# Reading every context block already transposed from HBM in an eight-core perceiver kernel

### What does this kernel compute?

```python
def reference(x, ctx_768, mask_BxS2_bk0, ...):
    x = x + _L0_xattn_ref(_layernorm(x, axis=-1), ctx_768, mask_BxS2_bk0, W_q, W_k, W_v, W_o, b_o)
    x = x + _L0_attn_ref(_layernorm(x, axis=-1), Wq, Wkv, Wo)
    x = x + _L0_ffn_ref(_layernorm(x, axis=-1), w_gate, w_up, w_down)
    return x

def _L0_xattn_ref(x, context, mask, W_q, W_k, W_v, W_o, b_o):
    # x [8, 128, 512], context [8, 2048, 384], 8 heads of 64
    q = (x @ W_q).reshape(b, n, HEADS, DIM_HEAD)
    k = (context @ W_k).reshape(b, j, HEADS, DIM_HEAD)
    v = (context @ W_v).reshape(b, j, HEADS, DIM_HEAD)
    sim = jnp.einsum('bihd,bjhd->bhij', q, k) * scale
    sim = jnp.where(mask[:, None, None, :], sim, max_neg)
    attn = jax.nn.softmax(sim, axis=-1)
    out = jnp.einsum('bhij,bjhd->bihd', attn, v).reshape(b, n, INNER)
    return out @ W_o + b_o
```

### What was edited?

Every block now comes transposed from HBM beside the plain one: `ctx_t` holds all 32 blocks. The transposes on TensorE and their two PSUM banks are gone; the scores use four banks instead of two. The ring of transposed blocks has four slots instead of two, the high parts three instead of two, and the ring of plain context six instead of eight. The scores take the low part of the context behind the six products with the high part. The first loads come in another order, and GpSimd's low part no longer waits for the transposes.

```diff
--- before.py
+++ after.py
@@ -30,7 +30,7 @@
 KT = QK // P
 STEPS = B * NQ
 LAG_T, LAG_V = 3, 4
-RAW, PROBS = 8, 5
+RAW, TURNED, HIGHS, PROBS = 6, 4, 3, 5
 PIECES = 8
 PIECE = D * F // P // PIECES
 
@@ -93,12 +93,11 @@
             return nc.alloc_sbuf_tensor_at(name, [P, *dims], dt, offset=BASE + int(1024 * kib))
 
 
-        ctxT_hi = at("ctxT_hi", 0, 2, CK, QK, dt=F32R)
-        ctxT_lo = at("ctxT_lo", 12, CK, QK, dt=F32R)
-        ctxT_raw = at("ctxT_raw", 18, 2, CK, QK)
-        ctxT_odd_lo = at("ctxT_odd_lo", 18, 2, CK, QK, dt=F32R)
-        ctx_raw = at("ctx_raw", 30, RAW, KT, CD)
-        ctx_lo = at("ctx_lo", 30, RAW, KT, CD, dt=F32R)
+        ctxT_hi = at("ctxT_hi", 0, HIGHS, CK, QK, dt=F32R)
+        ctxT_raw = at("ctxT_raw", 18, TURNED, CK, QK)
+        ctxT_lo = at("ctxT_lo", 18, TURNED, CK, QK, dt=F32R)
+        ctx_raw = at("ctx_raw", 42, RAW, KT, CD)
+        ctx_lo = at("ctx_lo", 42, RAW, KT, CD, dt=F32R)
         ctx_hi = at("ctx_hi", 78, 2, KT, CD, dt=F32R)
         probs = at("probs", 90, PROBS, QK)
         pT_hi = at("pT_hi", 100, QK, dt=F32R)
@@ -155,7 +154,7 @@
 
         bank = [es.enter_context(nc.psum_tensor(f"bank{i}", [P, 512], F32)) for i in range(8)]
         bank_b = [b[:, :].bitcast(BF16) for b in bank]
-        score_bank, ctxT_bank, pT_bank = bank[0:2], bank[2:4], bank[4:6]
+        score_bank, pT_bank = bank[0:4], bank[4:6]
         u_bank, side_bank = bank[6], bank[7]
         gate_bank, up_bank = [bank[0], bank[1], bank[2], bank[4]], [bank[5], bank[6], bank[7], bank[3]]
         oT_bank = [bank[0], bank[2]]
@@ -168,32 +167,36 @@
             return [es.enter_context(nc.semaphore(n)) for n in names.split()]
 
 
...
+        def slot(s):
+            return (s + RAW - STEPS % RAW) % RAW
 
 
 
@@ -211,14 +214,14 @@
                 b, q = quarter(n)
                 if n >= RAW:
                     sp.wait_ge(u_ps, n - RAW + 1)
-                sp.dma_start(ctx_raw[:, n % RAW], ctx[b, q * QK:(q + 1) * QK, :].rearrange("(p t) d -> p t d", t=KT)
-                             ).then_inc(ctx_in[n % RAW], 16)
+                sp.dma_start(ctx_raw[:, slot(n)], ctx[b, q * QK:(q + 1) * QK, :].rearrange("(p t) d -> p t d", t=KT)
+                             ).then_inc(ctx_in[slot(n)], 16)
 
             def load_turned(n):
                 b, q = quarter(n)
-                if n >= 4:
-                    sp.wait_ge(score_ps, n - 3)
-                sp.dma_start(ctxT_raw[:, n // 2 % 2], ctx_t[b, q // 2].rearrange("(k p) j -> p k j", p=P)).then_inc(ctxT_in[n // 2 % 2], 16)
+                if n >= TURNED:
+                    sp.wait_ge(score_ps, n - TURNED + 1)
+                sp.dma_start(ctxT_raw[:, n % TURNED], ctx_t[b, q].rearrange("(k p) j -> p k j", p=P)).then_inc(ctxT_in[n % TURNED], 16)
 
             def load_mask(b):
                 if b:
@@ -245,26 +248,24 @@
             sp.dma_start(ident[:], ident_in).then_inc(ident_in_done, 16)
             for m in range(DK):
                 sp.dma_start(wq_s[:, :, m * P:(m + 1) * P], rows(wq[:, m * P:(m + 1) * P])).then_inc(wq_in[m], 16)
+            for half in range(2):
+                sp.dma_start(wk_s[:, 2 * half:2 * half + 2], rows(wk_t[2 * half * P:(2 * half + 2) * P, :])).then_inc(wk_in[half], 16)
+            load_turned(0)
+            load_turned(1)
+            load_mask(0)
             load_ctx(0)
-            sp.dma_start(wk_s[:], rows(wk_t)).then_inc(wk_in, 16)
-            load_mask(0)
-            load_turned(1)
-            load_ctx(2)
-            load_ctx(1)
-            load_turned(3)
+            load_turned(2)
             load_mask(1)
             sp.dma_start(onehot_f[0:QL, :], onehot_in).then_inc(const_in, 16)
             sp.dma_start(apart_f[0:QL, :], apart_in).then_inc(const_in, 16)
             sp.dma_start(bo_s[:], bo.broadcast_to([P, D])).then_inc(bo_in, 16)
-            load_ctx(4)
-            load_ctx(3)
+            load_turned(3)
+            load_ctx(1)
             for s in range(STEPS):
-                if s % 2 and s + 4 < STEPS:
-                    load_turned(s + 4)
-                if s < 3:
-                    load_ctx((6, 5, 7)[s])
-                if RAW <= s + 4 < STEPS:
-                    load_ctx(s + 4)
+                if s + TURNED < STEPS:
+                    load_turned(s + TURNED)
+                if s + 2 < STEPS:
+                    load_ctx(s + 2)
                 for f in range(PIECES):
                     if s == ABS_STEP[f] - 2:
                         load_mlp(f)
@@ -304,8 +305,7 @@
 
             def context_low(s):
                 pool.wait_ge(ctx_hi_done, s // 2 + 1)
-                pool.wait_ge(ctxT_ps, CK * (s // 2 + 1))
-                nc.gpsimd.tensor_tensor(ctx_lo[:, s % RAW], ctx_raw[:, s % RAW], f32(ctx_hi[:, s // 2 % 2]), ALU.subtract
+                nc.gpsimd.tensor_tensor(ctx_lo[:, slot(s)], ctx_raw[:, slot(s)], f32(ctx_hi[:, s // 2 % 2]), ALU.subtract
                                         ).then_inc(ctx_lo_done, 1)
 
             pool.wait_ge(pool_const, 2)
@@ -339,15 +339,6 @@
                     last = tr(to[:, k * P:(k + 1) * P], source[:, k * P:(k + 1) * P], ident[:])
                 last.then_inc(done, 1)
 
-            def turn_context(s, k):
-                n = CK * (s // 2) + k
-                pe.wait_ge(ctx_in[s % RAW], 16 * (s // RAW) + 16)
-                if n >= 2:
-                    pe.wait_ge(ctxT_lo_done, n - 1)
-                for t in range(KT):
-                    last = tr(ctxT_bank[n % 2][:, t * P:(t + 1) * P], ctx_raw[:, s % RAW, t, k * P:(k + 1) * P], ident[:])
-                last.then_inc(ctxT_ps, 1)
-
 
             pe.wait_ge(pool_const, 2)
             keep_warm(11)
@@ -359,12 +350,11 @@
                 for k in range(DK):
                     last = mm(u_bank[:, m * P:(m + 1) * P], wq_s[:, k, m * P:(m + 1) * P], xnT[:, k, :], start=(k == 0), stop=(k == DK - 1))
             last.then_inc(qT_ps, 1)
-            for k in range(2):
-                turn_context(0, k)
             pe.wait_ge(qT_done, 1)
-            pe.wait_ge(wk_in, 16)
             for h in range(H):
                 o = DH * (h % 2)
+                if h % 4 == 0:
+                    pe.wait_ge(wk_in[h // 4], 16)
                 if h >= 4:
                     pe.wait_ge(qk_lo_done, h - 3)
                 for k in range(CK):
@@ -376,19 +366,16 @@
                 b, _ = quarter(s)
                 if s == 0:
                     pe.wait_ge(qk_lo_done, H)
-                if s >= 2:
-                    pe.wait_ge(masked, s - 1)
-                to = score_bank[s % 2][:]
+                if s >= 4:
+                    pe.wait_ge(masked, s - 3)
+                to = score_bank[s % 4][:]
+                pe.wait_ge(ctxT_hi_done, s + 1)
                 for k in range(CK):
-                    if s % 2:
-                        pe.wait_ge(odd_lo_done, s // 2 + 1)
-                        low = ctxT_odd_lo[:, s // 2 % 2, k, :]
-                    else:
-                        pe.wait_ge(ctxT_lo_done, CK * (s // 2) + k + 1)
-                        low = ctxT_lo[:, k, :]
-                    mm(to, qk_hi[:, k, b, :], ctxT_hi[:, s % 2, k, :], start=(k == 0), stop=False)
-                    mm(to, qk_hi[:, k, b, :], low, start=False, stop=False)
-                    last = mm(to, qk_lo[:, k, b, :], ctxT_hi[:, s % 2, k, :], start=False, stop=(k == CK - 1))
+                    mm(to, qk_hi[:, k, b, :], ctxT_hi[:, s % HIGHS, k, :], start=(k == 0), stop=False)
+                    mm(to, qk_lo[:, k, b, :], ctxT_hi[:, s % HIGHS, k, :], start=False, stop=False)
+                pe.wait_ge(ctxT_lo_done, s + 1)
+                for k in range(CK):
+                    last = mm(to, qk_hi[:, k, b, :], ctxT_lo[:, s % TURNED, k, :], start=False, stop=(k == CK - 1))
                 last.then_inc(score_ps, 1)
 
             def turn_probs(s):
@@ -408,9 +395,9 @@
                 to = u_bank[:, 0:CD]
                 if s % 2:
                     pe.wait_ge(pT_odd_done, s // 2 + 1)
-                    pe.wait_ge(ctx_in[s % RAW], 16 * (s // RAW) + 16)
+                    pe.wait_ge(ctx_in[slot(s)], 16 * (s // RAW) + 16)
                     for t in range(KT):
-                        last = mm(to, pT_odd[:, t * P:(t + 1) * P], ctx_raw[:, s % RAW, t, :], start=False, stop=(q == NQ - 1 and t == KT - 1))
+                        last = mm(to, pT_odd[:, t * P:(t + 1) * P], ctx_raw[:, slot(s), t, :], start=False, stop=(q == NQ - 1 and t == KT - 1))
                 else:
                     pe.wait_ge(pT_lo_done, s // 2 + 1)
                     if s < LOW_ON_DVE:
@@ -421,7 +408,7 @@
                         p_h, p_l = pT_hi[:, t * P:(t + 1) * P], pT_lo[:, t * P:(t + 1) * P]
                         high = ctx_hi[:, s // 2 % 2, t, :]
                         mm(to, p_h, high, start=(q == 0 and t == 0), stop=False)
-                        mm(to, p_h, ctx_lo[:, s % RAW, t, :], start=False, stop=False)
```

(94 more changed lines are left out.)

### What does the profiler show before the change?

The page is one execution under the profiler, slowest core; times in us unless marked ns, Lnnn a source line. Parts: engine busy times, 40 slices in busy tenths (PEclk is TensorE's granted clock), DMA queues, the critical chain, the costliest instruction groups (busy, mean ns, idle before and its releaser), DMA issues.

```text
span 329.7 us, 4282 instructions; the slowest of 8 cores (323.3 to 329.7 us)
## 1 busy us (share of the span) xinstructions
PE 296.4 (90%) x1574; PEld 239.5 (73%) x1574; DVE 206.1 (63%) x319; ACT 172.2 (52%) x300; POOL 86.2 (26%) x33
## 2 busy tenths in 40 slices
PE   7699887999998999899998799688989995999895
PEld 6587665977976778697796687666768994679662
DVE  2167433653559869876346997987448737736593
ACT  2265555686762657559576177474460653140232
POOL 1022440352054065025216306400000389000000
PEclk9968886888888888888889999999799999569999
DMA  6998998897976799699577599633999700000000
GB/s 166 243 345 290 329 323 260 254 290 156 333 236 168 239 258 281 212 268 297 181 214 219 163 272 253 242 128 124 275 328 332 250 2 0 0 0 2 0 0 34
DMA packets 23492, 65.66 MB, mean 199 GB/s; under 512 B 1552, under 2 KB 4256, under 8 KB 23472
## 3 DMA queue, kind: packets, MB, share of 16 engines
q1 hardware_dynamic: 23472, 65.39, 65.1%
HBM read 65.12 MB, written 0.26 MB: 198 GB/s over the span
## 4 chain that ended last, share of the span: by engine, by line
PE 64%; DVE 19%; DMA 8%; issue 4%; SPq 2%; ACT 1%; POOL 0%; DVEq 0%; ACTq 0%
PE bank L413 14%; DMA mlp_raw<-gate_t 5%; PE bank L348 5%; PE bank L389 5%; PE bank L391 5%; PE bank L390 5%; DVE ctxT_odd_lo L817 5%; PE bank L495 4%; DMA wk_s<-wk_t 3%; PE bank L401 3%; DVE tern L864 3%; PE bank L423 3%; PE bank L425 3%; PE bank L424 3%; PE bank L586 2%
## 5 line engine op out<-in xcount | busy, mean ns | idle before, releaser
L308 POOL TENSOR_TENSOR ctx_lo<-ctx_raw,ctx_hi 128x1536 fp32r<-128x1536 f32 x14 | 50.6, 3614 | 29.1 <-ACT ctx_hi L662 29.1
L806 DVE TENSOR_TENSOR ctxT_lo<-bank,ctxT_hi 128x512 fp32r<-128x512 f32 x48 | 31.7, 688 | 34.2 <-ACT ctxT_hi L636 34.0
L413 PE MATMUL bank<-ctx_raw,pT_odd 128*128 128x384 f32 x128 | 50.3, 542 | 0.0
L636 ACT CAST ctxT_hi<-bank 128x512 fp32r<-128x512 f32 x48 | 27.1, 589 | 42.2 <-PE bank L348 42.2
L389 PE MATMUL bank<-ctxT_hi,qk_hi 128*128 128x512 f32 x96 | 43.7, 455 | 2.6 <-DVE ctxT_odd_lo L817 2.0
L303 POOL TENSOR_SCALAR bias<-mask_s 128x2048 bf16<-128x2048 uint8 x8 | 15.2, 1900 | 110.1 <-DMA mask_s<-mask 96.8
L391 PE MATMUL bank<-ctxT_hi,qk_lo 128*128 128x512 f32 x96 | 40.4, 421 | 0.0
L817 DVE TENSOR_TENSOR ctxT_odd_lo<-ctxT_raw,ctxT_hi 128x1536 fp32r<-128x1536 f32 x16 | 36.4, 2277 | 1.4 <-ACT ctxT_hi L656 1.4
L413 PEld LDWEIGHTS bank<-ctx_raw,pT_odd 128*128 128x128 f32 x128 | 26.0, 213 | 15.4 <-issue 9.8
L348 PE MATMUL bank<-ident,ctx_raw 128*128 128x128 f32 x192 | 30.4, 302 | 7.2 <-DVE ctxT_lo L806 5.9
L348 PEld LDWEIGHTS bank<-ident,ctx_raw 128*128 128x128 f32 x192 | 25.1, 154 | 11.8 <-issue 8.0
(11 more groups left out here) (142 smaller groups left out, 535.4 us busy)
## 6 DMA issues: line engine op xcount, KB each, us to landing
ctx_raw<-ctx SPq DMA_DIRECT2D x32, 768.0 KB, 6.0
ctxT_raw<-ctx_t SPq DMA_DIRECT2D x16, 768.0 KB, 8.2
mlp_raw<-gate_t SPq DMA_DIRECT2D x8, 512.0 KB, 9.9
mlp_raw<-up_t SPq DMA_DIRECT2D x8, 512.0 KB, 6.1
mlp_raw<-down_t SPq DMA_DIRECT2D x8, 512.0 KB, 4.5
mask_s<-mask SPq DMA_DIRECT2D x8, 256.0 KB, 6.8
wq_s<-wq SPq DMA_DIRECT2D x1, 2048.0 KB, 18.2
wk_s<-wkv SPq DMA_DIRECT2D x1, 2048.0 KB, 21.9
```

What stands on the lines that cost most here:

```text
L308: nc.gpsimd.tensor_tensor(ctx_lo[:, s % RAW], ctx_raw[:, s % RAW], f32(ctx_hi[:, s // 2 % 2]), ALU.subtract).then_inc(ctx_lo_done, 1)
L413: last = mm(to, pT_odd[:, t * P:(t + 1) * P], ctx_raw[:, s % RAW, t, :], start=False, stop=(q == NQ - 1 and t == KT - 1))
L636: cp(ctxT_hi[:, 0, k, :], ctxT_bank[n % 2][:]).then_inc(ctxT_hi_done, 1)
L806: tt(ctxT_lo[:, k, :], ctxT_bank[n % 2][:], f32(ctxT_hi[:, 0, k, :]), ALU.subtract).then_inc(ctxT_lo_done, 1)
```

### What were the times without the change?

| | before |
|---|---|
| median of 3 runs | 325.0 us (324.46 to 328.77) |
| the profiled execution, slowest of 8 cores | span 329.7 us (cores 323.3 to 329.7) |
| TensorE (PE) busy | 296.4 us, 90% |
| VectorE (DVE) busy | 206.1 us, 63% |
| ScalarE (ACT) busy | 172.2 us, 52% |
| GpSimd (POOL) busy | 86.2 us, 26% |
| DMA | 65.66 MB, mean 199 GB/s |
| chain that ended last | PE 64%, DVE 19%, DMA 8%, issue 4% |

### What was expected?

The prediction took TensorE as the loop's bound before and DMA after: 25 us from transposes and some 3 us more, most of the 28 us handed back to DMA, so 8 us off 325, 317 us, range 306 to 328.

### Did it help?

The edit cost 5.8% of the run time.

The kernel after the change takes 344.26 us (median of 4 runs, 344.0 to 344.76) against 325.35 us before. The ratio is 1.0579, 95% interval 1.054 to 1.0618: 19 us slower. The last block's scores reach VectorE at 240.0 us of the span in the profiled core, against 226.0 us before, and what follows takes about as long as it did (342.2 - 240.0 = 102 us, 329.7 - 226.0 = 104 us). So the loss lies in the context loop: 14 us of it in these two profiled executions, whose spans differ by 12.5 us where the medians differ by 19.

A forecast was written before the change was run, and what follows sets the result against it.

The forecast's parts named there:

- The transposes lie on TensorE's path and are worth 25 us: Context loop: 1.58 us of transposes on the chain per even block, sixteen blocks, 25 us, all of it removed.
- DMA becomes the bound: Context loop: DMA, already 0.87 busy from 40 to 80 us, replaces TensorE as bound, handing back most of 28 us.
- The loop's 60 MB take 190 to 195 us in place of 200: Stretch from 40 to 240 us: about 60 MB to read instead of 47 MB, taking about 190 to 195 us, not 200.
- The rate of a busy queue: Queue 1 before the change: about 305 GB/s when busy, at which the loop's 60 MB take 196 us.
- the small gap: Context loop's DMA: only small gaps assumed, giving about 190 to 195 us for the stretch.
- the best slices' 330 GB/s: Best slices of the earlier profile page: 330 GB/s, at which the loop's 60 MB take 181 us.
- the 280 GB/s case: Turned blocks' 2 KB rows, eight cores reading, hold 280 GB/s: stretch 214 us, kernel about 338; slower by over 2%: 0.13.
- The four score banks and the low product moved last hide VectorE's larger work and bring some 3 us more: Context loop: VectorE's subtraction of whole turned blocks, on the chain in few places, mostly hidden; some 3 us more gained.
- What follows the last scores shifts with them: After the context loop: the work behind the last scores is unchanged and only moves in time with them.

### Why was the prediction wrong?

The main cause of the slowdown is the added traffic. The change took 25 us of work off TensorE and the kernel still became 19 us longer, so there are some 44 us to explain. The loop's DMA engines were 0.78 busy between 40 and 240 us and, with 12.6 MB more per core to read, are now 0.92 busy. With fourteen of the sixteen added loads put into the kernel before, whose work on the engines stayed as it was, it took 347.7 us against 326.5. Some of these 21 us may come from the waits that the spare loads needed (SyncE stood 22.7 us for them). With the same fourteen taken out of the new kernel it fell from 344.3 to 329.7 us. With them taken out of a new kernel in which GpSimd widens the next batch's mask behind its subtraction of the context's low part, and not ahead of it, it fell from 338.5 to 318.2 us. So the traffic costs 14.5 to 20 us in the new kernel. Two more causes add to it: the place of that mask in GpSimd's order (6 to 11.5 us), and GpSimd's subtraction itself (14 us, measured only with both others gone). With the loads taken out, the mask moved and the subtraction cut to a quarter the kernel took 303.8 us, 40 us less than the new one.

- **The transposes lie on TensorE's path and are worth 25 us: right in size, but not collected.** TensorE's busy time fell by 25 us. The kernel got below the one before only with fourteen of the added loads taken out and the mask put behind GpSimd's low part (318.2 us), and collected 23 us only when GpSimd also subtracted just a quarter (303.8 against 327.2 us). With the traffic on, the kernel with its transposes (347.7 us) and the one without (344.3 us) take nearly the same time.
- **DMA becomes the bound: right in the main, but not as throughput alone.** The new kernel's engines are 0.99 busy from 40 to 80 us and from 120 to 160 us, and TensorE's busy time from 40 to 80 us falls from 36.7 to 27.3 us. DMA's share of the chain rose from 8% to 22%, but the mask, a small load that lands late, has 13% of it.
- **The loop's 60 MB take 190 to 195 us in place of 200: this step failed.** The last scores came 14 us later (240.0 us for 226.0 us), where 5 to 10 us earlier were forecast. The rate of a busy queue was right: 77.97 MB in 73.8% of 342.2 us are 309 GB/s. What failed was the small gap. At the prediction's own 305 GB/s, 60 MB take 196 us without any gap, so 190 to 195 us counted on part of the best slices' 330 GB/s. Over 40 to 240 us the engines were busy 0.92 of the time and moved 284 GB/s, so 60 MB take 211 us. The prediction gave the 280 GB/s case, 338 us, as the way to be wrong. Its size came, outside the range, but not its reason: the busy queue was no slower, it stood idle at times. Part of that is the loop's own waiting, since a load is only issued when a slot of its ring is free: with the mask moved, the engines were 0.94 busy and moved 292 GB/s. The Trainium skill, "HBM Reference", Specifications (TRN2), has about 358 GB/s for each core when both of a domain stream; the best 8.6 us slice of the new kernel showed 371 and none of its 40 us stretches over 298, so as a plan for a loop that figure would have been too kind.
- **When each load lands was put at nothing: a term that was missing.** The prediction priced the traffic as throughput. A 768 KB plain block lands in 11.1 us in place of 6.0, and a mask in 10.9 in place of 6.8 at the median, 17.4 at most. GpSimd takes its work in order, with the next batch's mask ahead of the context's low part. In the order of the steps the mask is needed two steps later than it is widened, but TensorE stood for the low part behind it, 18.4 us in three waits. Moving that one operation gave 6 us with all loads in place (344.3 to 338.5 us) and 11.5 us with fourteen of them taken out (329.7 to 318.2 us). With those fourteen gone the mask still took 10.9 us at the median and led the chain, so its lateness does not come from the added bytes alone; the rest of its cause stays open. The steps are also shorter: those that lie between the mask's issue and the product behind it took 17.7 us in place of 21.2, which leaves less room.
- **GpSimd was not in the sum at all.** Cutting its subtraction to a quarter, in the kernel with fourteen loads fewer and the mask moved, was worth 14.4 us (318.2 to 303.8 us). VectorE's subtraction of a whole transposed block takes 1.75 us alone and up to 5.03 us; in the timeline the two engines' operations stretch when they overlap (4.17 us for VectorE's, and GpSimd's, which takes 3.4 alone, up to 4.98). Before the change half the blocks were subtracted out of PSUM, in pieces with one operand in SBUF, and none of the 48 pieces took over 0.7 us. The Trainium skill, "SBUF — State Buffer", section "Who interferes with whom", states that a VectorE instruction with two SBUF inputs contends with a GpSimd instruction that reads SBUF, that what they share is locked exclusively, and that one with at most one SBUF input, outside the 2-port modes, does not contend. By that rule the change doubled the blocks that can collide, and the trace agrees. With GpSimd's subtraction cut to a quarter, VectorE's unchanged work took 204.3 us in place of 229.8. How much of the 14.4 us is the collision, and how much the shorter operation itself, was not measured apart.
- **The four score banks and the low product moved last hide VectorE's larger work and bring some 3 us more: the first half held, the 3 us were not tested.** With a third of the subtraction for even blocks VectorE's group fell by 19 us and the kernel by 1 us (343.3 us), so with the full traffic VectorE's amount of work is not the cause.
- **What follows the last scores shifts with them: right.** It took 102 us for 104.

The deeper ring of transposed blocks, the shorter ring of plain ones, the four score banks and the place of the low product were never changed alone, so what each is worth stays open. So does the question whether the new kernel, with all its loads, would gain from the transposes once the mask and GpSimd's subtraction are out of the way.

### What carries over to other kernels?

Before work is moved from an engine to DMA, price the bytes at the rate of a busy queue with the gaps that a loop leaves, not at the rate of the best slices. Here the kernel before gave both bounds: 305 GB/s when busy, and 266 GB/s with gaps in the fullest 40 us stretch between 40 and 240 us, which for 60 MB gives an estimate of 196 to 226 us; at the 284 GB/s that came it was 211. Then ask of every load how much later it lands in a fuller queue, and which engine takes it in order ahead of something that is needed sooner: a 256 KB mask, widened two steps ahead of its use, led the chain. A saving on the busiest engine also shortens the time in which such chains hid, so list the chains that just fit before.

### What did the runs show of the hardware?

- Loads that nobody reads slowed a kernel whose DMA engines stood at 0.78: 11 MB more in some 200 us cost 21 us, SyncE's waits for them included, and a plain 768 KB block then took 10.9 us to land for 6.0.
- A TensorE that had been idle for most of 6 us was granted 0.50, the 1.2 GHz level, in the next 4 us. The products there took 0.53 us each where they took 0.33 us in the batch before, at a granted clock of 1.00, so a wait of 5.4 us cost some 2 us more behind it.
- VectorE's subtraction of 1,536 elements per partition between two SBUF tiles took from 1.74 to 5.03 us. The same work out of PSUM, in three pieces of 688 ns, took 2.06 us in all and never more than 0.7 us a piece, also beside GpSimd. Moving an operand from PSUM to SBUF made it faster alone (1.75 us) and slower on average (2.23 us).
- VectorE's subtraction between two SBUF tiles and GpSimd's subtraction hold each other up. In the kernel with fourteen loads taken out and the mask moved, cutting GpSimd's operation to a quarter took VectorE's averages from 2.11 and 2.96 us (blocks that were loaded, blocks that were not) to 1.99 and 1.86 us.
